# Language-model layer on one core: the tail after the last attention head laid out anew

### Which function is being tuned?

```
h = h + attention(_layernorm(h))
h = h + _L0_ffn_ref(_layernorm(h))

grouped = x.reshape(B, S // 16, 16, D)
cont_logits = einsum('bgtd,des->bgtes', grouped, controller) + tie
cont_perm = (cont_logits == max(cont_logits, axis=t)).astype(x.dtype)
intermediate = einsum('bgtd,desf->bgtesf', grouped, f1)
inner = relu(einsum('bgtesf,bgtes->bgesf', intermediate, cont_perm))
inter2 = einsum('bgesf,esfd->bgesd', inner, f2)
result = einsum('bgesd,bgtes->bgtd', inter2, cont_perm)
```

### What does the change do?

- `last_output`: both heads of a half batch go into the same bank and are summed there (the second head's matmuls don't start a new sum); VectorE adds two sums in place of four.
- The statistics' group of tiles 12 to 15 becomes two groups of two; GpSimd normalises tiles 8 to 11 itself, right after their `deviations`, and VectorE tiles 12 to 15.
- Batch 1's logits, tie breaking, maxima, choices and the clearing of the choice matrix (`clear_choices`, GpSimd) go by half batches. VectorE in place of ScalarE copies the first half of the transposed rows.
- `take(b, r)` waits for the copy of its own half of the choices. `first_product` and `second_product` are ordered by halves, the second half's row transposes and logits lie between the first products, and row transposes and results are grouped: 0, 1, then 2, 3, then results 0 to 2, row transposes 4 to 7, results 3 to 7.
- Copies of takes and of the second product are split 10 to 6 and 9 to 7 between ScalarE and VectorE; both rectifications of batch 1 are ScalarE's. Each product has PSUM banks of its own choice, each result a bank of its own.
- Of the eight stores ScalarE's queue issues the sixth and the eighth, SyncE's the others.

The diff, cut to its core:

```diff
-        NORMS = [(0, 4), (4, 8), (8, 16), (0, 8), (8, 12), (12, 16)]
+        NORMS = [(0, 4), (4, 8), (8, 16), (0, 8), (8, 12), (12, 14), (14, 16)]
-        LAST_OUTPUTS = [(0, 0, WORK), (1, 0, TRANS), (0, 1, TRANS + 1), (1, 1, WORK)]
-        ROW_BANKS = [2, 2, 2, PV_BANK, 2, PV_BANK, 2, PV_BANK]
-        RESULT_BANK = 0
+        ROW_BANKS = [(1, 3), (4, 5), (0, 2), (1, 3), (7, 0), (2, 1), (3, 4), (5, 6)]
+        RESULT_BANKS = [4, 5, 6, 7, 0, 2, 1, 3]
...
# GpSimd
-            clear_choices(0)
+            clear_choices(0, PAIRS // 2)
             deviations(4)
+            pool.wait_ge(rstd_done, 5)
+            for t in range(*NORMS[4]):
+                pool.tensor_scalar(x2[:, t, :], h_sb[:, t, :], mv[:, t, 0:1], rstd[:, t:t + 1],
+                                   ALU.subtract, ALU.mult).then_inc(x2_early, 1)
             deviations(5)
-            pool.wait_ge(logit_mm, 1)
-            clear_choices(1)
+            deviations(6)
+            for c in range(2):
+                pool.wait_ge(logit_mm, c + 1)
+                clear_choices((2 + c) * PAIRS // 4, (3 + c) * PAIRS // 4)
...
# TensorE
+            def last_output(head, c):
+
+                if head == 0:
+                    pe.wait_ge(work_read, drain.uses + c)
                 else:
+                    pe.wait_ge(o_done, B * CPB - (2 if c == 0 else 0))
+                return project_output(o_slot[:, head, :], wo_last[:, head, :], c, WORK, head)
...
+                    ins = pe.matmul(ps[:, bank, j * P:(j + 1) * P], src[:, tile * P:(tile + 1) * P], weights,
-                                    start=True, stop=True)
+                                    start=head is None or (head, j) == (0, 0), stop=head is None or (head, j) == (1, 3))
...
+            choice_transposes(0, 0)
+            choice_transposes(0, 1)
             take(0, 0)
+            pe.wait_ge(work_read, drain.uses + 2)
             take(0, 1)
+            pe.wait_ge(x2_early, 4)
+            take_copied(0, 0, 0)
+            normalised_rows(0)
+            take_copied(0, 0, 1)
+            last_logits(0)
+            for r in range(2):
+                for j in range(PPT):
+                    take_copied(0, r, j)
+            first_product(0, 0)
+            pe.wait_ge(x2_done, NT + 4)
+            normalised_rows(1)
+            first_product(0, 1)
+            last_logits(1)
+            choice_transposes(1, 0)
             second_product(0, 0)
+            pe.wait_ge(choose, 9)
+            pe.wait_ge(chosen_done, 3)
+            second_product(0, 1)
+            inter_copied(0, 0, 0)
+            choice_transposes(1, 1)
+            inter_copied(0, 0, 2)
+            inter_copied(0, 0, 3)
+            inter_copied(0, 1, 0)
+            take(1, 0)
+            inter_copied(0, 1, 1)
+            inter_copied(0, 1, 3)
+            take(1, 1)
...
+            row_transposes(0)
...
+            row_transposes(1)
...
+            first_product(1, 0)
+            first_product(1, 1)
+            row_transposes(2)
+            rows_copied(0)
+            row_transposes(3)
+            rows_copied(1)
+            pe.wait_ge(hid_done, 4)
             second_product(1, 0)
+            rows_copied(3)
+            second_product(1, 1)
+            inter_copied(1, 0, 0)
             results(0)
+            inter_copied(1, 0, 1)
             results(1)
+            inter_copied(1, 0, 2)
+            results(2)
+            inter_copied(1, 1, 2)
+            inter_copied(1, 1, 3)
+            row_transposes(4)
+            row_transposes(5)
+            pe.wait_ge(result_done, 1)
+            row_transposes(6)
+            pe.wait_ge(result_done, 3)
+            row_transposes(7)
+            for n in range(3, 8):
+                rows_copied(max(n, 4))
                 results(n)
...
# ScalarE, after the copies
+            store(5)
+            store(7)
...
# VectorE
+            for c in range(2):
+                dve.wait_ge(work_mm, drain.uses + c + 1)
+                add_output(NT + 4 * c, WORK)
+                dve.wait_ge(work_read, drain.uses + c + 1)
+                if c == 0:
+                    norm_statistics(4)
+                else:
+                    norm_statistics(5)
+                    norm_statistics(6)
+            take_copy(0, 0, 1)
+            normalise(5)
+            take_copy(0, 1, 0)
+            dve.wait_ge(x2t_mm, 1)
+            dve.tensor_copy(x2t[:, 2 * HALF:3 * HALF], ps[:, ROWS_BANKS[0], :]).then_inc(x2t_done, 1)
+            normalise(6)
+            choose_last(0)
+            choose_last(1)
+            inter_copy(0, 0, 1)
+            inter_copy(0, 0, 3)
+            inter_copy(0, 1, 1)
             dve.wait_ge(permt_mm, 4)
             dve.tensor_copy(*choice_parts(1, 1)).then_inc(chosen_done, 1)
+            take_copy(1, 0, 1)
+            take_copy(1, 0, 3)
+            take_copy(1, 1, 1)
+            take_copy(1, 1, 3)
+            for n in range(4):
+                row_copy(n)
...
+            for n in range(3):
+                add_residual(n)
+            for n in range(4, 8):
+                row_copy(n)
+            for n in range(3, 8):
                 add_residual(n)
```

More of the change, by code:

```diff
@@ L209, in layer_kernel @@
         x2_done = sem("x2_done")
+        x2_early = sem("x2_early")
         x2t_mm = sem("x2t_mm")
@@ L547, in _ @@
             run_pairs(sp, pair_loads)
-            for n in range(TILES // 2):
+            for n in (0, 1, 2, 3, 4, 6):
                 sp.wait_ge(result_done, n + 1)
@@ L817, in choice_transposes @@
+            last_output(1, 1).then_inc(work_mm, 1)
+            def choice_transposes(b, half):
+                pe.wait_ge(choose, 4 if b == 0 else 8 + 4 * half)
+                for t in range(4 * half, 4 * half + 4):
                     i = NT * b + t
-                    ins = pe.transpose(ps[:, CHOICE_BANKS[b][t // 4], t % 4 * P:(t % 4 + 1) * P],
+                    ins = pe.transpose(ps[:, CHOICE_BANKS[b][half], t % 4 * P:(t % 4 + 1) * P],
                                        x2t[:, i * P:(i + 1) * P], ident[:, :])
-                    if t % 4 == 3:
-                        ins.then_inc(permt_mm, 1)
+                ins.then_inc(permt_mm, 1)
@@ L925, in _ @@
             take(1, 0)
-            inter_copied(0)
+            inter_copied(0, 1, 1)
+            inter_copied(0, 1, 3)
             take(1, 1)
-            second_product(0, 1)
-            first_product(1)
+            take_copied(1, 0, 0)
+            take_copied(1, 0, 1)
             row_transposes(0)
+            take_copied(1, 0, 2)
+            take_copied(1, 0, 3)
+            row_transposes(1)
+            for j in range(PPT):
+                take_copied(1, 1, j)
+            first_product(1, 0)
@@ L1297, in largest, with break_ties @@
-            def largest(b):
-                dve.tensor_reduce(of_batch(group_max, b), of_batch(logit, b), AXX, ALU.max).then_inc(choose, 1)
-            def choices(b):
-                dve.wait_ge(choose, 4 * b + 2)
-                dve.wait_ge(perm_zero, b + 1)
+            CHOICE_PAIRS = [(0, PAIRS // 2), (PAIRS // 2, 3 * PAIRS // 4), (3 * PAIRS // 4, PAIRS)]
+            def break_ties(i, bank):
+                first, end = CHOICE_PAIRS[i]
+                return dve.tensor_tensor(
+                    logit[:, first:end, :],
+                    ps[:, bank, 0:(end - first) * GROUP].rearrange("p (j t) -> p j t", t=GROUP),
+                    tie[:, :].unsqueeze(1).broadcast_to([P, end - first, GROUP]), ALU.add)
@@ L1413, in _, with norm_statistics, normalise @@
             choices(0)
-            for i, (head, c, bank) in enumerate(LAST_OUTPUTS):
-                if head == 1:
-                    dve.wait_ge(work_read, drain.uses + i)
-                dve.wait_ge(work_mm, drain.uses + i + 1)
-                add_output(NT + 4 * c, bank)
-                if head == 1:
-                    dve.wait_ge(work_read, drain.uses + i + 1)
-                    for t in range(*NORMS[4 + c]):
-                        tile_statistics(t)
-                    variances(4 + c)
-            for g in (4, 5):
+            def norm_statistics(g):
+                for t in range(*NORMS[g]):
+                    tile_statistics(t)
+                variances(g)
+            def normalise(g):
                 dve.wait_ge(rstd_done, g + 1)
```

259 lines of the change are left out of this document (111 added, 148 removed).

### What does the profiler show before the change?

One profiled execution on the slowest core, in us unless ns is written; L12 is line 12 of the kernel. 1 busy time (PEld: TensorE's weight loads), 2 busy tenths in 40 slices (PEclk: granted clock), 3 DMA queues, 4 the chain that ended last, 5 costly groups with the idle time before them and its releaser, 6 DMA issues.

```text
span 490.8 us, 11385 instructions
## 1 busy us (share of the span) xinstructions
PE 470.6 (96%) x3840; PEld 403.8 (82%) x3840; DVE 421.0 (86%) x708; ACT 361.9 (74%) x686; POOL 299.5 (61%) x357
## 2 busy tenths in 40 slices
PE   2989999999999999999999999999999999999797
PEld 2955788888988898888888898889888988889685
DVE  5469989988998898889998899889988999979655
ACT  1258888887888788887888788877887788683643
POOL 2114697888667866875468866886688556752000
PEclk9999999999999999999999999999999999999999
DMA  6500009631963196353523493339333933000002
GB/s 234 219 1 0 2 11 211 135 87 27 201 126 85 25 200 132 85 116 68 110 64 87 88 202 66 87 82 203 69 85 77 201 76 85 1 2 2 3 14 76
DMA packets 29484, 44.78 MB, mean 91 GB/s; under 512 B 3200, under 2 KB 21120, under 8 KB 29184
## 3 DMA queue, kind: packets, MB, share of 16 engines
q1 hardware_dynamic: 28864, 44.21, 38.6%
q10 hardware_dynamic: 576, 0.00, 0.1%
HBM read 6.46 MB, written 1.05 MB: 15 GB/s over the span
## 4 chain that ended last, share of the span: by engine, by line
PE 89%; DVE 5%; ACT 2%; DMA 2%; issue 1%; POOL 0%; SPq 0%; DVEq 0%; ACTq 0%; POOLq 0%
PE ps L698 24%; PE ps L682 21%; PE ps L664 11%; PE ps L665 11%; PE ps L605 5%; PE ps L741 3%; PE ps L600 2%; PE ps L887 2%; DMA arena<-in_wqkv_rows 2%; PE ps L870 2%; DVE neg_max L1380 1%; DVE pt_lo L1364 1%; PE ps L901 1%; PE ps L575 1%; PE ps L563 1%
## 5 line engine op out<-in xcount | busy, mean ns | idle before, releaser
L1364 DVE TENSOR_TENSOR pt_lo<-ps,pt_hi 128x512 fp32r<-128x512 f32 x256 | 163.6, 681 | 1.6 <-ACT pt_hi L1041 1.6
L1380 DVE TENSOR_REDUCE neg_max<-ps 128x1 f32<-128x1024 f32 x128 | 156.6, 1223 | 9.0 <-PE ps L669 5.2
L1041 ACT ACTIVATE pt_hi<-ps 128x512 fp32r<-128x512 f32 x256 | 138.9, 596 | 31.6 <-PE ps L682 31.5
L440 POOL TENSOR_SCALAR probs<-probs,inv_sum 128x1024 f32<-128x1024 f32 x128 | 143.9, 1124 | 26.7 <-POOL inv_sum L437 26.7
L698 PE MATMUL ps<-pt_hi,v_slot 128*128 128x256 f32 x512 | 149.9, 324 | 0.0
L1061 ACT ACTIVATE probs<-ps,neg_max 128x1024 f32<-128x1024 f32 x128 | 142.4, 1113 | 4.5 <-DVE neg_max L1380 2.3
L682 PE MATMUL ps<-ident,probs 128*128 128x128 f32 x1024 | 133.0, 273 | 1.1 <-DVE pt_lo L1364 0.5
L682 PEld LDWEIGHTS ps<-ident,probs 128*128 128x128 f32 x1024 | 117.0, 140 | 15.0 <-DVE v_all L1284 0.7
L698 PE MATMUL ps<-pt_lo,v_slot 128*128 128x256 f32 x512 | 127.7, 282 | 0.0
L437 POOL TENSOR_TENSOR inv_sum<-row_sum,powers 128x1 f32<-128x1 f32 x128 | 70.4, 550 | 82.3 <-ACT probs L1061 82.3
L698 PEld LDWEIGHTS ps<-pt_hi,v_slot 128*128 128x128 f32 x512 | 96.8, 189 | 9.7 <-issue 9.7
(11 more groups left out here) (145 smaller groups left out, 395.2 us busy)
## 6 DMA issues: line engine op xcount, KB each, us to landing
q_st<-arena SPq DMA_DIRECT2D x28, 256.0 KB, 3.7
k_hi<-arena SPq DMA_DIRECT2D x28, 256.0 KB, 5.1
k_lo<-arena SPq DMA_DIRECT2D x28, 256.0 KB, 5.2
v_slot<-v_all SPq DMA_DIRECT2D x14, 512.0 KB, 3.9
arena<-arena SPq DMA_DIRECT2D x28, 256.0 KB, 4.9
f_sb<-in_f SPq DMA_DIRECT2D x2, 1024.0 KB, 10.3
x<-in_tok SPq DMA_DIRECT2D x2, 512.0 KB, 7.6
w_slot<-in_w_pairs SPq DMA_DIRECT2D x8, 128.0 KB, 2.0
```

The lines of the kernel that those rows point to most:

```text
L440: pool.tensor_scalar(probs[:, t % 4, :], probs[:, t % 4, :], inv_sum[:, t % 4:t % 4 + 1], 1.0, ALU.mult, ALU.mult).then_inc(norm_done, 1)
L1041: act.activation(dst, ps[:, transposes_bank(t, a, drain), :].rearrange("p (j c) -> p j c", c=P), ACT.Copy).then_inc(hi_done, 1)
L1364: dve.tensor_tensor(pt_lo[at], ps[:, transposes_bank(t, a, drain), :].rearrange("p (j c) -> p j c", c=P), pt_hi[at].bitcast(F32), ALU.subt ...
L1380: dve.tensor_reduce(neg_max[:, t % 4:t % 4 + 1], ps[:, SCORES + 2 * (t % 2):SCORES + 2 * (t % 2) + 2, :].rearrange("p a c -> p (a c)"), AX ...
```

### What were the times without the change?

| | us |
|---|---|
| median of three executions | 493.22 |
| the profiled execution | 492.9 |
| its span, first to last instruction | 490.8 |
| TensorE busy | 470.6 (96%) |
| VectorE busy | 421.0 (86%) |
| ScalarE busy | 361.9 (74%) |
| GpSimd busy | 299.5 (61%) |

### What happened to the run time?

The edit saved 0.58% of the run time.

The changed kernel takes 490.38 us (median of six executions, 489.82 to 490.68), the kernel before 493.14 on the same chip (six, 492.19 to 493.6). The ratio is 0.9942, with a 95% interval of 0.9931 to 0.9952: faster by 0.58%, 2.8 us, against a forecast of 2.3. The profiled execution took 490.32 with a span of 488.3. The forecast's range holds the time, but its sum is made of steps that missed by more than the total did, in both directions. That it came so near is partly luck, and the experiments ask where the steps went wrong.

A forecast was written before the change was run, and what follows sets the result against it. TensorE's chain, 89% of the span, was taken as the bound. Idle savings 1.94 plus order of products 0.67 minus stores 0.3 gave 2.3 us, so 490.6 profiled and 490.9 us as median, range 489.2 to 492.2 (8 in 10).

The forecast's parts named there:

- (1): TensorE's idle 0.80 before the first take: one copy of choices now suffices, saving 0.55 us.
- (2): TensorE's idle 1.15 before the logits, waiting for copies of transposed rows: becomes 1.25, losing 0.1 us.
- (3): TensorE's idle 0.88 before batch 1's choices' transposes: work by halves covers the wait, saving 0.88 us.
- (4): TensorE's idle 0.51 before the second pair of takes, waiting for second-product copies: about 0.15 stays, saving 0.35 us.
- (5): TensorE's 0.56 us issue pause inside first_product(1), without a semaphore: untouched by the change, so kept.
- (6): TensorE's idle 0.26 before the last results: four results now precede the last transpose's use, saving 0.26 us.
- order of products: TensorE's array shape changes fall from 23 to 18; three at 0.19 and two at 0.05 save 0.67 us.
- stores, end: Last stores, issued closer together, queue and land 0.3 us later; the last addition still ends about 0.48 after the last result.
- the price of GpSimd's tile: GpSimd's normalisation of tiles 8 to 11: 0.31 us each, bounds 0.14 and 0.61; priced at nothing up to about 0.7.
- rival (C): GpSimd's normalisation becomes the chain; above 1.3 us a tile the kernel is slower, 494.5 at 1.6; chance 0.06.
- rival (A): Results in a run keep 0.57 us each, or stores hold the end: gain 1.1, time 492.1; chance 0.18.
- rival (B): More idle goes: the 0.56 issue pause and 0.8 of the logits' wait; gain 3.7, time 489.5; chance 0.14.

The follow-up runs named there:

- e5: Changed kernel with the two heads' last outputs in banks of their own and four VectorE sums: tail 36.70 us against 34.49, median 491.76, ratio to before 0.9971.
- e7: Kernel before with only the first take waiting for just the first copy of batch 0's choices: tail 37.49 us against 38.09, one execution 491.97.
- e3: Changed kernel with GpSimd's four normalisations written in three instruction forms (some values wrong): tail 33.79 us against 34.49, one execution 491.75.
- e2: Changed kernel with tiles 8 to 11 normalised by VectorE again instead of GpSimd: tail 34.88 us against 34.49, median 490.89, ratio to before 0.9959.
- e1: Changed kernel with row transposes 4 to 7 and results 3 to 7 alternating again: tail 35.15 us against 34.49, median 490.37, ratio to before 0.9957.
- e8: Kernel before with row transposes and results going in pairs, nothing else: tail 38.28 us against 38.09, one execution 492.58.
- b2: Kernel before with 16 already met TensorE waits between batch 0's choices' transposes and its first take: tail 38.60 us against 38.09, one execution 495.62.
- b1: Kernel before with 40 already met TensorE waits ahead of batch 0's second product of the second half: tail 41.94 us against 38.09, one execution 498.6.
- e6: Changed kernel with all eight stores issued by SyncE: tail 35.96 us against 34.49, median 490.17, ratio to before 0.9924.
- a1: Changed kernel run again as it is: tail 34.46 us against 34.49, median 490.40, ratio to before 0.9949.
- e4: Changed kernel with VectorE's copy of the transposed rows moved to second place before the first logits: tail 33.85 us against 34.49, median 489.56, ratio to before 0.9924.

### Why the prediction came out where it did

In the order of its sum, from the profiled executions:

| step | predicted | measured |
|---|---|---|
| (1) take | saves 0.55 | 0.80 to 0.31: 0.49 |
| (2) logits | loses 0.10 | 1.15 to 1.75: loses 0.60 |
| (3) choices of batch 1 | saves 0.88 | 0.88 |
| (4) second takes | saves 0.35 | 0.51 to 0.42: 0.09 |
| (5) issue pause | kept | gone: 0.56 |
| (6) last results | saves 0.26 | 0.26 |
| order of products | 0.67 | 33.45 - 31.52 = 1.93 |
| stores, end | loses 0.3 | 0.25, and 0.01 more behind the last result |
| start of the tail | none | loses 0.85 |
| sum | 2.3 | 2.5 |

**Steps that held.** The take began at 452.71 - 0.85 = 451.86 (forecast 451.8), GpSimd's first power at 449.34 (449.35); no idle time is left before batch 1's choices; additions and results are level at the end; the stores cost what was taken. e5 confirms the common bank by itself; e7 confirms the earlier take, though in the old order only 0.36 of its 0.49 reach the logits.

**Its own signs.** The logits began at 457.12, past the 457 that was to prove the forecast wrong, but 0.85 of that is the later start: counted from the same start it is 456.27. They waited 1.75 and not 1.2 to 1.3, GpSimd's tiles ended at 453.59 so counted and not before 452, and the last addition at 485.01 and not near 486.3. The row transposes wait for no copies, and 2.44 lie behind the last addition, under the limit of 2.6.

**The step that failed first: the price of GpSimd's tile.** The term "0.31 a tile, up to 0.61" was taken from a row with another form of the operation, one operand by partition. The true 0.78 lies above the upper bound, which a cast had set: an operation with fewer operands is no upper bound. What the forecast said of the consequence was right in kind: past some price the powers behind the tiles push the rest, by 0.4 for each 0.1. But the limit of 0.7 was too high. The first power behind the tiles takes 0.71 before VectorE can normalise (the 454.44 row above), and the forecast wants that normalisation at 453.1 + 0.64 = 453.74. From 450.5 on that leaves about 0.63 a tile, an estimate from these rows; 0.78 is 0.15 above it, so four tiles make 0.6, and the logits came 0.5 late. e3 agrees: with 2.37 / 4 = 0.59 a tile the logits waited 1.14, no longer than the forecast's 1.25. So the price of the tile explains the whole miss of (2). That is the beginning of rival (C), stopped short of costing more than the move gave (e2). The Trainium skill (GPSIMD Engine Reference, section 3.1) has an elementwise operation on GpSimd, an addition of two tensors of 2048 columns, at 1.96 times VectorE's; by that a tile was estimated at 0.58. Here it is 0.78 / 0.30 = 2.6 times, so the measurement is dearer than the page and much dearer than the row that I preferred to it.

**The step that failed most: the order of products.** Work fell by 1.93, not 0.67. The forecast counted 23 changes of shape against 18 over the whole tail and priced the difference. But the two halves of the tail differ. From `first_product(1)` and the row transposes on (468.43 before, 468.37 after) there were 16 changes and are 6; ahead of that there were 7 and are 12. In the second half work fell by 1.88, and ten times e1's 0.17 are 1.7. The rows add up to it:

| second half, from start to start, without idle time | before | after |
|---|---|---|
| eight row transposes | 8.13 | 7.38 |
| eight results | 4.72 | 3.96 |
| the two second products | 3.89 | 3.73 |
| the first product of batch 1 | 2.14 | 1.93 |
| sum | 18.88 | 17.00 |

In the first half work is 14.52, before 14.57: the cut of the choices' transposes and of the first product into halves cost some 0.3, and the two takes side by side gave as much back. So the five changes added there cost far less than the ten taken away behind it gave, and a net count of five could not show that.

The Trainium skill (TensorEngine Tiling (Array Packing), section Key Properties) says that each change of mode drains the engine. In the second half the changes did cost 0.17 to 0.19 each on average, which agrees, so the discount to 0.05 for two of them is not borne out; it is at most 0.28 of the miss. The price is not the same in the first half, where five more cost some 0.3 together. The last five results start 0.44 apart on average (482.98 to 484.75), between the 0.40 of the forecast and rival (A)'s 0.57. e8 shows the limit of this term: alone it gives nothing.

**The step "kept": the issue pause.** That nothing in the change touches it was wrong; its place seems to hang on which instructions lie ahead of it (b2). It is absent from all profiles of the changed kernel and its relatives, and present in all of the kernel before and its relatives but b1. That is the first part of rival (B).

**(4)** left 0.42 instead of 0.15. The profile names VectorE's copy, which ends at 466.08, but by the program the first of the two takes waits for ScalarE's (0, 1, 0), as the forecast has it. ScalarE's row starts at 465.39 and its first copy takes 0.60, until 465.99; the take begins at 466.33. What the forecast put at nothing is the 0.34 between the two; the second profile has 0.33 of idle time there.

The misses of the tail add up: -0.06 - 0.50 - 0.26 + 0.56 = -0.26 in idle time, +1.26 in work. The tail and the stores gained 3.35, about one us more than forecast, and a later start took 0.85 of it back in the profiled execution. That the sum came to 2.5 against 2.3 is luck: work and the issue pause gave 1.8 more than forecast, and the logits, the takes and the later start took 1.7 of that back. Medians of 2.8 and 2.9 below the kernel before lie between. Whether the changed program also begins its tail later on average is not settled: where the clock stayed up before the tail, the starts of the changed kernel and its relatives lie between 450.25 and 451.46, those of the kernel before and its relatives between 450.28 and 451.61.

### What carries over to other kernels?

Price an operation from a row of the same form, operands by partition counted; where there is none, leave the upper end of its bound open instead of closing it with a simpler operation. Count changes of array shape stretch by stretch, each with a price from that stretch, and not as one net number; change the order of the copies along with the order of the products. In a queue, look for the one instruction that the critical engine waits for, and put it ahead of those that are wanted later: the move of one copy brought another 0.6 us in the tail, which a whole new layout had left lying.

### What did the runs show of the hardware that was not expected?

- A GpSimd scalar operation with two operands by partition took 0.79 us for 128 columns and 1.21 for 256, one with an operand by partition and a constant 0.37 for 128 (e3; the first two subtract, the last multiplies).
- After idle times of 1.77 and 1.97 us TensorE's granted clock fell to its lower level in two profiles (e6, e5), and after ones of 1.74 to 1.77 in after, a1, e1 and e2 it did not. It also fell behind one of 0.95 in three profiles (e3, e4, b2), and not in the eleven others that have it.
- A wait of TensorE that is already met is not free: 40 of them came with 1.52 us of idle time (b1).
- A pause without a semaphore, 0.29 to 0.88 us long, stood behind 72 of 128 records of one product in three profiles (before, e7, e8), and behind 68 when 16 waits were added ahead of it (b2).
- The 24 products of the setup, the same in all kernels, took 4.4 to 5.5 us in different executions.
